# Attention pipeline on one core: query projections one head earlier, placed behind scores and turn; values in one block

## The edit

The projection of head h+2 moves from before the scores of the last step of head h to the first step of head h, behind that step's scores and turn. Rope is done for head h+2, at the second step of head h (before: head h+1, first step), and high stands at the start of a head's first step (before: end of the second). The values of a pair are one block of 16 matrix multiplications at step 11 (before: steps 11 and 12). The reciprocal, its spread, rcT and oT come one step earlier; within a step rcT and oT keep their places. The output projection uses psO alone, in steps 6, 7, 9 and 10.

```diff
-    APPLY, BROADCAST, OUTPUT = 11, 13, 7
-    TAIL = OUTPUT + CH + 1
+    APPLY, BROADCAST, OUTPUT = 11, 12, (6, 7, 9, 10)
+    TAIL = OUTPUT[-1] + 2
...
             def step(b, n, made, prior, more):        # TensorE
                 g = due(n, APPLY, made, prior)
                 if g is not None and g % 8 == 0:
-                    values(b, g // 8, (0, 1), prior)
-                g = due(n, APPLY + 1, made, prior)
-                if g is not None and g % 8 == 0:
-                    values(b, g // 8, (2, 3), prior)
-                if made and n % CH == CH - 1 and (more or n // CH + 2 < AH):
-                    queries(b, n // CH + 2, first=not prior and n // CH + 2 < 6)
+                    values(b, g // 8, prior)
                 if made:
                     scores(b, n, prior)
                 g = due(n, 2, made, prior)
                 if g is not None:
                     turn(b, g, prior)
+                if made and n % CH == 0 and (more or n // CH + 2 < AH):
+                    queries(b, n // CH + 2, first=not prior and n // CH + 2 < 6)
...
             def step(b, n, made, prior, more):        # ScalarE
+                if made and n % CH == 0 and (more or n // CH < AH - 1):
+                    high(b, n // CH + 1)
                 g = due(n, 3, made, prior)
                 if g is not None and g % CH < CH - 1:
...
                     if h >= 2 or prior:
-                        act.wait_ge(s.at_pv, (b * APAIRS + h // 2 - 1) * CH + i + 1)
+                        act.wait_ge(s.at_pv, b * APAIRS + h // 2)
...
-                    if n % CH == 1 and (more or n // CH < AH - 1):
-                        high(b, n // CH + 1)
...
             def step(b, n, made, prior, more):        # VectorE
-                if prior and n in (OUTPUT + 2, OUTPUT + 4):
-                    gated(b, (n - OUTPUT) // 2 - 1)
+                for half in range(2):
+                    if prior and n == OUTPUT[2 * half + 1] + 1:
+                        gated(b, half)
...
-                    if n % CH == 0 and (more or n // CH < AH - 1):
-                        rope(b, n // CH + 1, prior)
-                    if more and n == (AH - 2) * CH:
+                    if n % CH == 1 and (more or n // CH + 2 < AH):
+                        rope(b, n // CH + 2, prior)
+                    if more and n == (AH - 3) * CH + 1:
                         split_part(b + 1, qin, 0, s.at_qin)
...
-                g = due(n, 9, made, prior)
+                g = due(n, 8, made, prior)
```

More of the change, by code:

```diff
@@ L1595, in queries @@
                         pe.wait_ge(s.at_rcT, b * APAIRS + pr - 2)
-                    if h == 4 and not first:
-                        pe.wait_ge(s.at_sg, 2 * b)
                     mm = split_matmul(pe, psQ[1][:, :], [w[:, pr % APAIRS, :] for w in wqs2], [x[:, :] for x in qin])
@@ L1631, in turn, with values @@
                 mm.then_inc(s.at_turned, 1)
[L1633 to L1645, removed]
+            def values(b, pr, prior):
+                evacuated(b, 8 * pr + 6)
+                evacuated(b, 8 * pr + 7)
+                if pr > 0 or prior:
+                    pe.wait_ge(s.at_oT, b * APAIRS + pr)
+                if pr == 0:
+                    pe.wait_ge(s.at_vin, b + 1)
+                    if prior:
+                        pe.wait_ge(s.at_sg, 2 * b)
+                for j in range(CH):
                     for hh in range(2):
@@ L1648, in values @@
                                        start=(j == 0), stop=(j == CH - 1))
-                    mm.then_inc(s.at_pv, 1)
+                mm.then_inc(s.at_pv, 1)
             def spread(b, pr, more):
@@ L1657, in spread, with output @@
                 mm.then_inc(s.at_spread, 1)
-            def output(b, c, made):
+            def output(b, c):
                 if c == 0:
                     pe.wait_ge(s.at_oT, b * APAIRS)
-                if c == 2 and made:
-                    pe.wait_ge(s.at_sin, b * APAIRS + 2)
                 if c == 2:
-                    pe.wait_ge(s.at_rcT, b * APAIRS)
+                    pe.wait_ge(s.at_sg, 2 * b - 1)
                 for pr in range(APAIRS):
-                    mm = pe.matmul([psO, psQ[1]][c // 2][:, c % 2 * D:(c % 2 + 1) * D], oT[:, pr, c * 128:(c + 1) * 128], wvo[:, pr, :],
+                    mm = pe.matmul(psO[:, c % 2 * D:(c % 2 + 1) * D], oT[:, pr, c * 128:(c + 1) * 128], wvo[:, pr, :],
                                    start=(pr == 0), stop=(pr == APAIRS - 1))
@@ L1707, in step @@
                     spread(b, g // 8, more or (made and n < BROADCAST))
-                if prior and OUTPUT <= n < OUTPUT + CH:
-                    output(b, n - OUTPUT, made)
+                if prior and n in OUTPUT:
+                    output(b, OUTPUT.index(n))
             rows(pe, begin, step)
@@ L1787, in gated @@
                 dve.wait_ge(s.at_out_ready, 2 * (b - 1) + half + 1)
-                dve.tensor_tensor(g1[:, 2 * half:2 * half + 2, :], [psO, psQ[1]][half][:, :].rearrange("p (c d) -> p c d", d=D),
+                dve.tensor_tensor(g1[:, 2 * half:2 * half + 2, :], psO[:, :].rearrange("p (c d) -> p c d", d=D),
                                   m.moe[:, bass.ds((b - 1) * CH + 2 * half, 2), :], ALU.mult).then_inc(s.at_sg, 1)
@@ L1814, in begin @@
                 rope(0, 0, prior=False)
+                rope(0, 1, prior=False)
             def step(b, n, made, prior, more):
-                if prior and n in (OUTPUT + 2, OUTPUT + 4):
-                    gated(b, (n - OUTPUT) // 2 - 1)
+                for half in range(2):
+                    if prior and n == OUTPUT[2 * half + 1] + 1:
+                        gated(b, half)
                 g = due(n, 3, made, prior)
@@ L1823, in step @@
                     if h >= 2 or prior:
-                        dve.wait_ge(s.at_pv, (b * APAIRS + h // 2) * CH)
+                        dve.wait_ge(s.at_pv, b * APAIRS + h // 2)
                     dve.tensor_copy(turned_rows(PT[h % 2], CH - 1), psT[g % 2][:, :].rearrange("p (j x) -> p j x", x=128))\
@@ L1847, in step @@
                     dve.wait_ge(s.at_rcT, b * APAIRS + pr + 1)
-                    dve.wait_ge(s.at_pv, (b * APAIRS + pr + 1) * CH)
+                    dve.wait_ge(s.at_pv, b * APAIRS + pr + 1)
                     dve.tensor_tensor(oT[:, pr % APAIRS, :], psO[:, :], rcT[:, :], ALU.mult).then_inc(s.at_oT, 1)
-                if prior and n == OUTPUT and made:
+                if prior and n == OUTPUT[0] and made:
                     values_of(b)
-                if prior and n == OUTPUT + CH:
+                if prior and n == OUTPUT[-1] + 1:
                     finish(b)
```

## What the kernel has to compute

```python
q_c = _rmsnorm(x @ wq_down.T, q_norm_w)
q_nope = (q_c @ wq_up.T).reshape(bs, seq_len, H, NOPE)      # H = 16
q_pe = _apply_rope((q_c @ wq_rope.T).reshape(bs, seq_len, H, ROPE), cos, sin)
kv_up = (kv_c @ wkv_up.T).reshape(bs, seq_len, H, NOPE + VDIM)
...
scores = jnp.einsum('bqhd,bkhd->bhqk', q, k) * scale
scores = jnp.where(causal[None, None], scores, -jnp.inf)
probs = jax.nn.softmax(scores, axis=-1)
out = jnp.einsum('bhqk,bkhv->bqhv', probs, v).reshape(bs, seq_len, H * VDIM)
return out @ wo.T
...
x = x + s * silu(gate)
```

## Where the time went without the edit

| what | value |
|---|---|
| time, median of 3 | 2176.95 us (2170.64 to 2184.01) |
| profiled execution: its time, its span | 2174.54 us, 2172.7 us |
| granted TensorE clock, mean of the span | 0.956 |
| span 1700 to 1800 us: PE, DVE, ACT, POOL busy | 89.02, 51.84, 47.58, 37.17 us |
| span 1900 to 2000 us: PE, DVE, ACT, POOL busy | 94.20, 48.04, 49.32, 39.14 us |
| granted clock in those two | 1.00, 1.00 |
| mean of one, 1700 to 2000 us: ScalarE high (L1717), copy of a turned unit (L1743), rcT (L1756) | 629, 375 to 382, 581 ns |
| mean of one: read of the exponential's sum (L1748) | 199 ns |
| mean of one: GpSimd addition (L1877), rest (L1879) | 1292, 1276 ns |
| mean of one: VectorE oT (L1849), rope cosine (L1767) | 692, 681 ns |

### Profiler output for the unedited kernel

How to read it: one execution, slowest core, us unless ns; L and a number is a source line. 1 busy time by engine, 2 the same in 40 slices (tenths; PEclk the granted TensorE clock), 3 DMA queues, 4 the chain that set the end, 5 groups by cost and what they waited for, 6 DMA issues and landing times. The chain is left out here.

```text
span 2172.7 us, 31571 instructions
## 1 busy us (share of the span) xinstructions
PE 1938.7 (89%) x11368; PEld 1588.2 (73%) x11368; DVE 1505.6 (69%) x2213; ACT 1030.2 (47%) x1667; POOL 685.1 (32%) x574
## 2 busy tenths in 40 slices
PE   5988998999998998999999998488887989899898
PEld 4777887887887887887878878376664666576665
DVE  6658977978878887788797793477754555545453
ACT  3445645655556556456465462111114545445453
POOL 3023423323333333333343234110003433334342
PEclk8889999999999999999999998689997999999999
DMA  4001111111011111111111002300000000000000
GB/s 152 1 25 44 30 49 35 30 50 45 26 44 45 30 47 40 27 49 45 40 30 44 27 28 80 130 1 1 0 27 8 1 1 11 2 11 1 10 1 10
DMA packets 89668, 69.33 MB, mean 32 GB/s; under 512 B 5377, under 2 KB 86433, under 8 KB 89249
## 3 DMA queue, kind: packets, MB, share of 16 engines
q1 hardware_dynamic: 89536, 67.43, 10.6%
HBM read 65.06 MB, written 2.36 MB: 31 GB/s over the span
## 5 line engine op out<-in xcount | busy, mean ns | idle before, releaser
L800 DVE SCALAR_TENSOR_TENSOR conv<-piece,w,conv 128x1022 f32<-128x1022 f32 (+2 forms) x480 | 613.6, 1279 | 62.8 <-ACT conv L715 48.5
L77 PE MATMUL piece<-xnT_hi,w_hi 128*128 128x512 f32 x768 | 325.7, 424 | 4.9 <-DVE conv L800 4.1
L79 PE MATMUL piece<-xnT_hi,w_lo 128*128 128x512 f32 x768 | 308.1, 401 | 0.0
L78 PE MATMUL piece<-xnT_lo,w_hi 128*128 128x512 f32 x768 | 307.3, 400 | 0.0
L960 POOL TENSOR_TENSOR rs<-rs,minus_half 128x8 f32<-128x8 f32 x64 | 105.0, 1640 | 586.6 <-DVE rs L876 586.6
L715 ACT ACTIVATE conv<-piece,w 128x1024 f32<-128x1024 f32 x160 | 177.2, 1108 | 178.8 <-PE piece L79 178.8
L1830 DVE TENSOR_REDUCE at_nm<-at_S 128x1 f32<-128x128 f32 (+3 forms) x256 | 124.4, 486 | 193.5 <-PE at_S L1616 193.2
L1748 ACT ACTIVATE at_P<-at_S,at_nm 128x128 f32<-128x128 f32 (+3 forms) x256 | 135.0, 527 | 205.7 <-DVE at_nm L1830 201.7
L726 ACT ACTIVATE conv<-conv 128x1024 f32<-128x1024 f32 x160 | 168.6, 1054 | 38.6 <-DVE conv L800 37.9
L77 PEld LDWEIGHTS piece<-xnT_hi,w_hi 128*128 128x128 f32 x768 | 147.9, 193 | 36.3 <-issue 6.9
L79 PEld LDWEIGHTS piece<-xnT_hi,w_lo 128*128 128x128 f32 x768 | 147.5, 192 | 35.9
(11 more groups left out here) (257 smaller groups left out, 4115.8 us busy)
## 6 DMA issues: line engine op xcount, KB each, us to landing
L<-cs_rows SPq DMA_DIRECT2D x64, 512.0 KB, 5.1
w<-in_w_pack SPq DMA_DIRECT2D x16, 778.0 KB, 4.3
conv<-in_x SPq DMA_DIRECT2D x8, 512.0 KB, 7.1
conv<-in_d_w SPq DMA_DIRECT2D x2, 1024.0 KB
wo<-in_w_out SPq DMA_DIRECT2D x8, 256.0 KB, 4.6
mi_ew<-in_expert_w SPq DMA_DIRECT2D x1, 2048.0 KB
conv<-in_woT SPq DMA_DIRECT2D x1, 2048.0 KB, 16.4
out<-acc SPq DMA_DIRECT2D x4, 512.0 KB, 3.0
```

The lines of the kernel that those rows point to most:

```text
L77: pe.matmul(out, w[0], x[0], start=first, stop=False)
L78: pe.matmul(out, w[0], x[1], start=False, stop=False)
L79: return pe.matmul(out, w[1], x[0], start=False, stop=last)
L800: dve.scalar_tensor_tensor(dst, piece[slot][:, :, 0:T - k], tap_w(u, ch, TAPS - 1 - k), dst, ALU.mult, ALU.add)\
```

## Forecast, written ahead of the run

It took TensorE, busy about nine tenths of the attention, as the bound, so only waits count: plus 1.2, plus 1.8, minus 1, about 2 us a pair, by 30 pairs 60 us at most, taken as 50: 2227 us, range 2172 to 2265.

## On the chip

The kernel now needs 0.79% more time.

The changed kernel took 2194.79 us, median of 7 runs (2192.29 to 2207.36), against 2178.63 us of the kernel before in the same sessions: a ratio of 1.0079, 95% interval 1.0058 to 1.0101. It is slower, by 12.6 to 22 us. The prediction was 2227 us, slower by 50 us.

What follows compares the result with a forecast made beforehand.

Steps and rivals of the forecast that it cites:

- a wait of some 1.5 us ahead of the value block: Every other head's second step: VectorE needs about 2.7 us after the scores, TensorE has 1.1 us of work left.
- the term of plus 1.2: Cost per pair ahead of the value block: TensorE waits some 1.5 us there, against about 0.3 before.
- a second wait of 1.5 to 2 us: Behind the value block, up to the turn before the even projection: TensorE has about 5.4 us of work, needs 7.3.
- forecast 3.3 us: After the value block, ScalarE does exponential, high, copy, exponential and rcT in a row, about 3.3 us.
- the late projection can't fill these waits: The projection stands behind the turn that waits, so it can't fill TensorE's waits; VectorE idles during it.
- the waits that go: Idle time removed per pair: 0.38 us at the spread, 0.34 at a head's scores, about 1 us with pipeline drain.
- the work of every engine for the same: In the attention, the change leaves the work on every engine the same; only waits are gained or lost.
- the second term: Plus 1.8 us a pair for TensorE's wait behind the value block, ahead of the turn before the even projection.
- 30 pairs: About 2 us lost per pair, times 30 pairs since row starts carry the output projection: 60 us at most.
- slower by over 1%: Outcome for the whole kernel's time given chance 0.70; within 1% had 0.18, faster by over 1% 0.12.
- Its way to the other side: ScalarE and VectorE catch up during the projections, only the value block's wait remains: 2150 us; no separate chance given.

## Afterwards

### Why the prediction was right in its direction and wrong in its size

The main cause, shown: two places in the new order make TensorE wait. The rope of an even head (two products on VectorE) stands ahead of the copy that the value block waits for, which costs a wait of 1.20 us a pair of heads; and the query projection stands behind the step's scores and turn, where it can't fill the turn's wait of 0.48 us. The change as made takes 1.0079 of the time of the kernel before and 14.19 us a pair, against 13.62 before. With the rope alone put behind the copy the kernel took 2174.26 us, 0.9965 of before (0.9941 to 0.9988), 13.45 us a pair; with the projection alone put ahead of scores and turn 2177.78 us, 0.9970 (0.9950 to 0.9990), 13.50 us a pair; with both 2158.07 us, 0.9881 (0.9844 to 0.9919), 12.78 us a pair.

The turn ahead of an even head's projection has to wait for a chain: exponential, high, copy, exponential and rcT on ScalarE, then oT, copy and maximum on VectorE, then exponential and copy on ScalarE. Behind that turn the projection's 1.5 us can't fill the wait; ahead of it they fill it wholly (0.48 us of idle time, then none). The wait ahead of the value block is still 1.20 us with the projection in front.

The earlier spread, rcT and oT lengthen the same chain: put back alone they gave 2183.12 us, 1.0000 of before (0.9976 to 1.0025), 13.66 us a pair. Any one of the three repairs takes back the loss or nearly all of it, so the loss is a balance, not one piece.

Point by point:

- The prediction named a wait of some 1.5 us ahead of the value block, from maximum, two rope products and copy on VectorE (about 2.7 us, against 1.1 us of work left for TensorE). Right in mechanism, near in size: 1.20 us, and it vanished when the rope was moved behind the copy. Before, TensorE was idle there for 0.11 us (from 1848.39 to 1848.50), not 0.3, so the term of plus 1.2 measured 1.09. From the turn that follows those scores (1858.08) to the end of the copy (1860.49) it is 2.4 us, not 2.7, as VectorE's 0.68 us products start only 0.59 to 0.60 us apart.
- It named a second wait of 1.5 to 2 us ahead of the turn before the even projection, and put it at 1.8 in the sum. This is the step that failed, by its size and not by its mechanism: 0.18 and 0.48 us of idle time, 0.66 together. The stretch from the end of the block's scores (1849.76 us) to the turn (1855.90) was 6.1 us, not 7.3. The part that was off is ScalarE's: forecast 3.3 us from the first exponential to the end of rcT, measured 2.40 (1850.53 to 1852.93), although the durations of its instructions there add up to 3.06 us (0.69, 0.19, 0.62, 0.38, 0.37, 0.21, 0.60). In these rows the next instruction starts about 0.1 us before the end of the last one, so the chain on one engine is shorter than the sum of its rows. The VectorE part (forecast 2, measured 2.04 from the end of rcT at 1852.93 to that of the 384-wide maximum at 1854.97) and the last part (1, measured 0.85) were near; but the VectorE part begins with 0.29 us in which VectorE was at the rope product of the odd head (1852.63 to 1853.31), which the prediction's chain left out. The Trainium skill, "Perfetto Trace Analysis", section "DVE / Act Engine Instruction", has the reported time run until the writes are acknowledged, while the next instruction may begin its prefetch earlier; the trace agrees, with products of 0.68 us that start 0.60 us apart.
- It said that the late projection can't fill these waits. Right, and worth 0.69 us a pair: the gain with the projection ahead.
- It took about 1 us a pair for the waits that go (0.38 us at the spread, 0.34 us at a head's scores, with the pipeline's drain). They did go; all of TensorE's idle time before was 0.97 us a pair.
- It held the work of every engine for the same. TensorE's busy time fell from 12.65 to 12.32 us a pair, and the sum had no term for it. Why it fell wasn't traced; the joining of the two value pieces isn't the reason, as with two pieces put back alone it was 12.36. That joining gives 0.33 us a pair (14.52 against 14.19 us), 0.30 of them as a shorter wait of a turn (0.48 with two pieces, 0.18 with one), which the 0.66 us above already hold.
- The sum a pair, then: TensorE's idle time rose from 0.97 to 1.87 us, nearly all of it the three waits of 1.20, 0.18 and 0.48, plus 0.90; its busy time fell by 0.33; that makes plus 0.57, where 2 was forecast. The first wait, all the idle time that went and the fall of the busy time nearly cancel (1.20 less 0.97 less 0.33 is minus 0.10), so the direction hung on the second term, and that had about a third of its forecast size.
- It multiplied by 30 pairs, for at most 60 us, and took 50. The attention of the profiled execution grew by 10.9 us. The five intervals between the first six value blocks of a row lost 2.0, 2.8, 2.6 and 2.6 us in the four rows, 9.9 together. The rest of the first row gave back 1.6 us, that of the others lost 0.2 to 0.3 each, and 1.9 us were lost ahead of the first value block. So the factor, too, was nearer to 20 than to 30.
- It gave 0.70 to slower by over 1% and 0.18 to within 1%. The measured 0.79% lies in the latter.
- Its way to the other side, where only the value block's wait remains, was priced at 2150 us. With the projection ahead of scores and turn nearly that state was reached (1.20 us, and 0.17 at a turn), and the time was 2177.78 us; it took the removal of that wait too to reach 2158.07 us.

The measured 0.79% is 17 us and the attention of the two traces differs by 10.9. The profiled execution of the kernel before was 4 us below its median of 2178.63 us, and in it the attention began earliest of all eight traces. The remainder can be scatter of the stages ahead, or a cost of the changed program there; this wasn't settled.

That the engines themselves, and not the order, set a limit near 13.5 us a pair is ruled out by the kernel with the projection ahead and the rope behind the copy: 2158.07 us, 0.9881 of before (0.9844 to 0.9919), a pair in 12.78 us with no wait ahead of the block. Queries a head earlier and values in one block, with those two places put right, gain 0.84 us a pair; as made, they lose 0.57.

### What to carry to other kernels

With engines that work in order, long work that depends on nothing near (a projection for two heads on) belongs in front of the instruction that will wait, not behind it: the same 1.5 us cost 0.69 us a pair in the one place and hid the wait in the other. When work is moved earlier, look at what each engine does between the producer and the next consumer: here the products of an even head slipped ahead of a copy that the value block needed, 1.2 us. Take the length of a chain on one engine from the starts of its instructions in a timeline, not from the sum of their durations, which here was 3.06 us for 2.40 us.

### What the runs showed that was not expected

Three single repairs, at places that look independent, each gave back 0.53 to 0.74 us a pair, but they don't add up alike: projection and rope add almost fully (1.41 us together for 0.69 and 0.74), projection and oT only in part (0.81 us together for 0.69 and 0.53), as the one fills and the other shortens the same wait. Removing a wait can lengthen another: with the rope behind the copy the turn's wait went from 0.48 to 1.08 us.
